# Image 1's six adding DMAs of a two-image Haar-convolution and channel-mixing kernel given to VectorE

## The chip, the cores and the metric

One Trainium2 chip, all 8 cores. Each core works on 2 of the 16 images by itself; no core waits for another. The time is the device time in microseconds (us) of the slowest core, the median over the runs shown.

## What is computed

The input is 16 images of 256 channels and 128x128 pixels, in float32. Two layers, each with a residual:

```
x = x + L0(gn(x))     # gn: group norm, 32 groups
x = x + L1(gn(x))     # L1: 1x1 convolution, W = softplus(P) * mask + eps * eye
# L0: the first 64 channels go through a Haar transform, a depthwise 3x3 convolution
#     of one band each and the inverse transform; the other 192 pass.
#     Then, for all channels: silu(y * scale + shift) with batch-norm constants
```

The second group norm needs the mean and the mean square of layer 0's result over a whole image before the first product of layer 1 can be formed.

## The kernel before, in words

A core holds an image as chunks of 128 partitions x 1024 words: parts a and d of 8 chunks each (channels 0 to 63 and 192 to 255, two row halves over the partitions) and part c of 16 chunks (channels 64 to 191). The order of every engine's work is written out by hand in the strings ACT_ORDER, DVE_ORDER, PE_ORDER, POOL_ORDER and SP_ORDER; `silu_c1 7` is step silu of part c of image 1, chunk 7. Each engine goes through its string in order, and a step that waits holds everything behind it on that engine.

Layer 0 of image 1 ends, for each chunk of part c, in three steps:

- `silu_c1 k` (ScalarE, line 678) writes silu(scale * x + shift) into one of three buffers `silu` (0 to 2, taken in turn in the order 0 9 1 5 8 7 4 2 13 14 6 10 12 3 11 15, the first of them in buffer 1) and sums it. It waits until the buffer's previous user is done (`wait_free`).
- the addition of the buffer onto the chunk in `xs_all`: `add_c1 k` on VectorE (line 984), or `copy_c1 k`, a DMA issued by GpSimd (POOL) that adds as it writes (line 781).
- `square_c1 k`, the sum of squares of the result, on ScalarE (line 702, into `junk`) or on VectorE (line 990, which writes its squares over the silu buffer).

Before the change chunks 7 2 6 12 3 11 of image 1 are added by DMA, and the other ten by VectorE. The squares of 4 13 14 15 11 3 are VectorE's.

While this goes on, TensorE forms layer 1 of image 0: per output tile e one half `product_t` (parts a and d, line 543) and one half `product_c` (part c, line 551), into a ring of three PSUM banks. `empty` moves a finished tile to a stage buffer with the bias (ScalarE line 731, VectorE line 1106), and SP stores it (line 462).

At the end of image 1's layer 0 stands a chain. `stats2_c1` (VectorE, lines 1007 to 1014) waits for all squares of part c; TensorE sums it over the groups (line 528); `weights_c1` (VectorE, lines 1034 to 1094, `rm_ready` at line 1068) makes part c's weights from it; `bias_sums1` (TensorE, line 534) and `product_c1 0` follow. `weights_ad1` has done the same for parts a and d before. Image 1's products use operands split in a high and a low part: `high1 j` (ScalarE, line 723) and `low1 j` (VectorE, line 1085). `high1 2` waits until every user of silu buffers 0 and 1 is done, since its tile overlaps them; on ScalarE `empty0 30 31` stand right behind it.

TensorE's order around it is `product_c0 29, result0 30, product_t0 31, product_t1 0, product_c0 31, stats2_c1 0, product_t1 1 2, bias_sums1 0, product_c1 0 1 2`. `product_t1 0` needs the bank that `empty0 29` (VectorE) frees, and `product_t1 1` the one that `empty0 30` frees.

Of the kernel before, what the change touches and what calls it, by code (L numbers as in the profile page):

```python
# [77 lines left out]
def steps(text):  # L78

    return [(name[:-1], int(name[-1]), int(k)) for name, *ks in map(str.split, text.split(",")) for k in ks]  # L80
# [29 lines left out]
    bn_d1 6 1, stats1 1, add_a1 3, scales1 1, bn_c1 0, add_a1 5, add_d1 5 0, empty0 11, add_d1 7 6, bn_c1 1,  # L110
    square_d1 6, add_d1 1, empty0 13 14, bn_c1 3, add_d1 2, add_a1 6, bn_c1 2 4 5 6 7 11 8, add_d1 4, empty0 18,
    add_d1 3, add_a1 7, bn_c1 9 10 13 12 15 14, stats1 2, scales1 2, stats2_ad1 0, add_c1 0 9 1, empty0 23,
    add_c1 5 8 4, empty0 24, square_c1 4, empty0 25 26, add_c1 13, square_c1 13, add_c1 14, square_c1 14, empty0
    27, low1 0, add_c1 10, weights_ad1 0, low1 1, empty0 29, add_c1 15, square_c1 15 11 3, stats2_c1 0, low1 2,
    weights_c1 0, low1 3, bias1 0, empty1 0, low1 4 5 6 7 8 9, empty1 6, low1 10 11 12 13, empty1 11, low1 14
    15, empty1 12, low1 16, empty1 14, low1 17 18 19 20, empty1 17, low1 21, empty1 18, low1 22 23, empty1 21,
    low1 24 25, empty1 23, low1 26 27 28 29, empty1 27, low1 30 31
""")

PE_ORDER = steps("""  # L120
# [12 lines left out]
""")  # L133

POOL_ORDER = steps("""
    vertical0 0 2 4 5 6 7, vertical1 0, copy_d0 3, vertical1 1 2 3 4 5, copy_c0 3 4, vertical1 6, copy_c0 5 2,
    copy_c1 7 2 6 12 3 11
""")


# [1079 lines left out]
```

## Time and profile before

| | |
|---|---|
| median of 3 runs | 343.47 us (343.09 to 344.0) |
| the profiled execution | 344.45 us |
| its span on the slowest core (core 3) | 342.6 us |
| spans of the eight cores | 333.8 to 342.6 us |
| TensorE, VectorE, ScalarE, GpSimd busy, share of the span | 88%, 77%, 66%, 11% |

The span runs from the first to the last instruction of a core; the profiled execution's own time is 1.85 us longer than its longest span. The busy shares are averages over stages that differ: loading and the statistics of the first image, the first image's products beside the second image's layer 0, and the second image's products at the end.

### The profile page before, as it was taken

What the parts mean: (1) busy time and instruction counts of PE and PEld (TensorE: products, weight loads), DVE (VectorE), ACT (ScalarE), POOL (GpSimd) and SP (SyncE); (2) the same over time, 40 slices, a digit from 0 to 9 for tenths busy, and PEclk for the clock granted to TensorE, in tenths of its full rate; (3) what the DMA queues carried; (4) which work ended last, traced back from release to release, by engine and by line L of the source; (5) the groups of instructions that cost most, each with busy time, mean ns of one, the idle gap of its engine ahead of it and who ended that gap; (6) DMA issues with size and microseconds to landing.
All of it is one profiled execution on the core that took longest, in us unless ns stands there. A gap on an engine that the chain in (4) does not pass through costs nothing.

```text
span 342.6 us, 3618 instructions; the slowest of 8 cores (333.8 to 342.6 us)
## 1 busy us (share of the span) xinstructions
PE 301.4 (88%) x1180; PEld 159.9 (47%) x1180; DVE 264.0 (77%) x503; ACT 227.5 (66%) x300; POOL 38.9 (11%) x44
## 2 busy tenths in 40 slices
PE   0198989639799899799999979999699999999994
PEld 0043434214344444244444323434477787777773
DVE  5798999999988995987679879999744645574640
ACT  4007996967999039629949869999646673634643
POOL 1362002465310000000000000122000000000000
PEclk9999999969989999899999998999899999999998
DMA  7999999982886736668879782989533543535354
GB/s 188 308 335 331 354 310 329 339 257 53 168 168 122 234 135 147 283 176 317 289 277 350 224 331 90 235 248 211 199 123 127 232 194 141 227 126 235 152 228 184
DMA packets 21155, 76.90 MB, mean 224 GB/s; under 512 B 2320, under 2 KB 3344, under 8 KB 20496
## 3 DMA queue, kind: packets, MB, share of 16 engines
q1 hardware_dynamic: 19552, 68.28, 56.4%
q0 software_dynamic: 1584, 8.39, 12.4%
q8 instruction: 9, 0.15, 0.2%
q14 instruction: 10, 0.08, 0.1%
HBM read 34.58 MB, written 33.55 MB: 199 GB/s over the span
## 4 chain that ended last, share of the span: by engine, by line
PE 56%; DVE 20%; DMA 13%; issue 5%; ACT 2%; POOL 1%; SPq 1%; ACTq 0%; DVEq 0%; POOLq 0%
PE mm L551 23%; PE mm L543 22%; DVE bnst L865 7%; DMA xs_all<-in_x 5%; PE mm L512 5%; DMA xs_all<-silu 5%; PE bias_scratch L492 4%; DMA out_x<-stage 3%; DVE xs_all L984 2%; DVE small_values L817 2%; ACT silu L678 2%; DVE xs_all L938 1%; DVE silu L990 1%; SPq L457 1%; PE bias_scratch L534 1%
## 5 line engine op out<-in xcount | busy, mean ns | idle before, releaser
L865 DVE BATCH_NORM_STATS2 bnst<-xs_all 128x6 f32<-128x512 f32 x100 | 62.1, 682 | 7.6 <-DMA xs_all<-in_x 7.5
L512 PE MATMUL mm<-xs_all,lhs 128*128 128x512 f32 x96 | 48.3, 658 | 17.6 <-DVE xs_all L938 17.6
L543 PE MATMUL mm<-xs_all,lhs 64*128 64x512 f32 x256 | 60.4, 612 | 0.8 <-ACT stage L731 0.6
L1085 DVE TENSOR_TENSOR parts<-xs_all,parts 128x1024 fp32r<-128x1024 f32 x32 | 38.4, 1221 | 20.8 <-ACT parts L723 20.6
L731 ACT ACTIVATE stage<-mm,small_values 128x1024 f32<-128x1024 f32 x26 | 28.8, 1108 | 32.7 <-PE mm L551 24.5
L702 ACT ACTIVATE junk<-xs_all 128x1024 fp8e4<-128x1024 f32 (+1 forms) x37 | 49.1, 1326 | 1.9 <-DVE xs_all L984 0.7
L543 PE MATMUL mm<-parts 64*128 64x512 f32 x384 | 48.8, 405 | 0.2 <-ACT xs_all L731 0.2
L551 PE MATMUL mm<-parts 128*128 128x512 f32 x192 | 46.5, 396 | 0.0
L723 ACT ACTIVATE parts<-xs_all 128x1024 fp32r<-128x1024 f32 x32 | 32.8, 1052 | 20.3 <-PE mm L551 13.9
L543 PEld LDWEIGHTS mm<-parts 64*128 64x128 f32 x384 | 36.9, 190 | 11.3 <-issue 2.1
L543 PEld LDWEIGHTS mm<-xs_all,lhs 64*128 64x128 f32 x256 | 24.0, 192 | 35.4 <-issue 33.0
L551 PEld LDWEIGHTS mm<-parts 128*128 128x128 f32 x192 | 35.3, 188 | 10.3 <-issue 2.5
L512 PEld LDWEIGHTS mm<-xs_all,lhs 128*128 128x128 f32 x96 | 19.7, 211 | 41.9 <-issue 41.9
L551 PE MATMUL mm<-xs_all,lhs 128*128 128x512 f32 x80 | 36.8, 610 | 2.1 <-DVE stage L1106 2.1
L1106 DVE TENSOR_SCALAR stage<-mm,small_values 128x1024 f32<-128x1024 f32 x18 | 23.1, 1283 | 18.4 <-PE mm L543 8.8
L678 ACT ACTIVATE silu<-xs_all,small_values 128x1024 f32<-128x1024 f32 (+1 forms) x26 | 33.7, 1296 | 3.5 <-DVE small_values L920 1.1
L731 ACT ACTIVATE xs_all<-mm,small_values 128x1024 f32<-128x1024 f32 x16 | 17.7, 1109 | 21.3 <-PE mm L551 13.7
L984 DVE TENSOR_TENSOR xs_all<-xs_all,silu 128x1024 f32<-128x1024 f32 (+1 forms) x19 | 24.0, 1277 | 3.7 <-ACT silu L678 3.7
L551 PEld LDWEIGHTS mm<-xs_all,lhs 128*128 128x128 f32 x80 | 14.6, 190 | 21.7 <-issue 18.8
L551 PE MATMUL mm<-last_c,lhs 128*128 128x512 f32 x48 | 24.4, 644 | 0.0
L512 PE MATMUL mm<-xs_all,u 128*128 128x512 f32 x48 | 21.9, 592 | 0.0
L694 ACT ACTIVATE junk<-xs_all 128x1024 fp8e4<-128x1024 f32 x8 | 8.4, 1056 | 19.9 <-DMA xs_all<-in_x 19.4
(129 smaller groups left out, 296.8 us busy)
## 6 DMA issues: line engine op xcount, KB each, us to landing
xs_all<-in_x SPq DMA_DIRECT2D x58, 512.0 KB, 13.0
out_x<-stage SPq DMA_DIRECT2D x44, 512.0 KB, 3.1
out_x<-xs_all SPq DMA_DIRECT2D x20, 512.0 KB, 2.8
last_c<-in_x SPq DMA_DIRECT2D x6, 512.0 KB, 19.5
xs_all<-stage POOLq DMA_DIRECT2D x3, 1024.0 KB, 7.0
xs_all<-silu POOLq DMA_DIRECT2D x6, 512.0 KB, 5.2
xs_all<-silu POOLq DMA_DIRECT2D x1, 1024.0 KB, 7.0
last_c<-silu POOLq DMA_DIRECT2D x1, 1024.0 KB, 7.0
```

The source lines that it names most:

```text
L492: last = pe.matmul(sums_bank(part), grp_half, chunk_of(part, 0, q)[:, h * HALF:(h + 1) * HALF], start=(of[0][2], 0) == (q, h), stop=(of[-1 ...
L512: last = pe.matmul(conv_bank(pb), tap_matrix(tap), cpad[:, pb * BROWS + dy:pb * BROWS + dy + BROWS, dx:dx + QW], start=tap == 0, stop=tap ...
L543: last = pe.matmul(buffer[:, a * HALF:(a + 1) * HALF], lhs_of[lanes, 1 + i, m * P:(m + 1) * P], chunk[lanes, :], start=first and i == 0, s ...
L551: last = pe.matmul(buffer[:, a * HALF:(a + 1) * HALF], lhs_of[:, 0, m * P:(m + 1) * P], chunk, start=first, stop=last_of_unit)
L678: act.activation(silu_unit(name, n, q), tile_of(part, n, q), ACT.Silu, scale=pas_s[:, n, part:part + 1], bias=pas_b[:, n, part:part + 1], ...
L702: act.activation(junk[:, 0:GRAIN[n] * CHUNK], x1, ACT.Square, saturate=False, accum_out=squares[:, n, column:column + 1]).then_inc(squared ...
L723: act.activation(in_two(high_tile(j)), halves(LAST, j)[0], ACT.Identity).then_inc(high_ready, 1)
L731: act.activation(stage_buffer(at), mm[at % RING][:, :], ACT.Identity, bias=bias[:, n, e % 2:e % 2 + 1]).then_inc(emptied_act, 1)
L865: last = dve.bn_stats(bnst[:, row + h, :], chunk_of(part, n, q)[:, h * HALF:(h + 1) * HALF])
L984: dve.tensor_tensor(x1, x1, silu_unit(name, n, k), ALU.add).then_inc(added_dve, 1)
L1085: dve.tensor_tensor(in_two(low_tile(j)), halves(LAST, j)[0], in_two(high_tile(j)), ALU.subtract) \
L1106: dve.tensor_scalar(stage_buffer(at), mm[at % RING][:, :], bias[:, n, e % 2:e % 2 + 1], None, ALU.add) \
```

## The change

In GpSimd's order the six adding DMAs of image 1 go. In VectorE's order six additions `add_c1` 7, 2, 6, 12, 3 and 11 come in. The order of all other steps, on every engine, is the same.

```
-    add_c1 5 8 4, empty0 24, square_c1 4, empty0 25 26, add_c1 13, square_c1 13, add_c1 14, square_c1 14, empty0
-    27, low1 0, add_c1 10, weights_ad1 0, low1 1, empty0 29, add_c1 15, square_c1 15 11 3, stats2_c1 0, low1 2,
-    weights_c1 0, low1 3, bias1 0, empty1 0, low1 4 5 6 7 8 9, ...
+    add_c1 5 8 7 4, empty0 24, add_c1 2, square_c1 4, empty0 25 26, add_c1 13, square_c1 13, add_c1 6 14,
+    square_c1 14, empty0 27, low1 0, add_c1 12 10, weights_ad1 0, add_c1 3 11, low1 1, empty0 29, add_c1 15,
+    square_c1 15 11 3, stats2_c1 0, low1 2, weights_c1 0, low1 3, bias1 0, empty1 0, low1 4 5 6 7 8 9, ...

 POOL_ORDER = steps("""
-    vertical0 0 2 4 5 6 7, vertical1 0, copy_d0 3, vertical1 1 2 3 4 5, copy_c0 3 4, vertical1 6, copy_c0 5 2,
-    copy_c1 7 2 6 12 3 11
+    vertical0 0 2 4 5 6 7, vertical1 0, copy_d0 3, vertical1 1 2 3 4 5, copy_c0 3 4, vertical1 6, copy_c0 5 2
```

What waited for one of the six DMAs (the chunk's square, the silu that takes the buffer next, `high1 2`) now waits for VectorE's addition, by the counter that the other additions use.

## Rows read from the trace of the kernel before

**Rows 1.** Chain that ended last, core 3, in time: start us, duration us, what.

```profile
235.01 5.98 DMA xs_all<-silu
...
243.40 1.11 ACT xs_all L731
```

**Rows 2.** Busy us of the engines in two stretches of core 3.

```profile
211.40:244.00 32.60, 29.04 (x100) 11.42 (x99) 29.94 (x55) 30.23 (x49) 5.19 (x6) 1.00 0.80 210
250.40:338.40 88.00, 87.94 (x542) 67.86 (x541) 45.62 (x39) 49.95 (x50) 0.00 (x0) 1.00 0.44 177
```

**Rows 3.** VectorE's timeline, core 3: start, duration, line; in brackets idle before.

```profile
215.26 1.23 DVE L984 TENSOR_TENSOR xs_all<-xs_all,silu 128x1024 f32<-128x1024 f32 x1 [0.27 <-ACT silu L678]
...
220.42 1.28 DVE L1106 TENSOR_SCALAR stage<-mm,small_values 128x1024 f32<-128x1024 f32 x1 [0.41 <-PE mm L543]
...
228.75 1.22 DVE L984 TENSOR_TENSOR xs_all<-xs_all,silu 128x1024 f32<-128x1024 f32 x1
229.89 0.15 DVE L1034 TENSOR_SCALAR small_values<-scratch 128x2 f32<-128x2 f32 x1
...
241.01 1.23 DVE L990 SCALAR_TENSOR_TENSOR silu<-xs_all 128x1024 f32<-128x1024 f32 x1 [1.25 <-DMA xs_all<-silu]
...
247.35 0.16 DVE L1068 TENSOR_TENSOR small_values<-small_values 128x1 f32<-128x1 f32 x1
```

**Rows 4.** ScalarE's timeline, core 3.

```profile
222.84 1.24 ACT L678 ACTIVATE silu<-xs_all,small_values 128x1024 f32<-128x1024 f32 x1 [0.72 <-DMA xs_all<-silu]
...
242.44 1.06 ACT L723 ACTIVATE parts<-xs_all 128x1024 fp32r<-128x1024 f32 x1 [0.84 <-DVE silu L990]
```

**Rows 5.** TensorE's timeline, core 3.

```profile
237.42 1.66 PE L543 MATMUL mm<-parts 64*128 64x512 f32 x12
239.01 1.98 PE L551 MATMUL mm<-last_c,lhs 128*128 128x512 f32 x4
244.00 0.38 PE L528 MATMUL scratch<-small_values,cn 128*128 128x2 f32 x2 [3.01 <-DVE small_values L1014]
244.55 4.61 PE L543 MATMUL mm<-parts 64*128 64x512 f32 x24 [0.17 <-ACT xs_all L731]
...
250.45 5.73 PE L551 MATMUL mm<-parts 128*128 128x512 f32 x24
```

**Rows 6.** TensorE's timeline, core 4, the same steps.

```profile
236.69 0.38 PE L528 MATMUL scratch<-small_values,cn 128*128 128x2 f32 x2 [3.01 <-DVE small_values L1014]
237.24 3.02 PE L543 MATMUL mm<-parts 64*128 64x512 f32 x24 [0.17 <-ACT xs_all L731]
...
241.62 1.64 PE L551 MATMUL mm<-parts 128*128 128x512 f32 x6
```

**Rows 7.** Stretches of 1 us, core 3; third number from the end: granted TensorE clock.

```profile
245.00:246.00 1.00, 1.00 (x8) 0.81 (x6) 0.83 (x7) 1.00 (x2) 0.00 (x0) 0.50 0.65 258
...
247.00:248.00 1.00, 1.00 (x8) 0.81 (x6) 0.90 (x5) 0.00 (x0) 0.00 (x0) 0.50 1.00 406
248.00:249.00 1.00, 1.00 (x10) 0.58 (x6) 0.88 (x3) 0.00 (x0) 0.00 (x0) 0.82 0.09 33
```

**Rows 8.** The same view, core 4, among the steps of rows 6.

```profile
238.00:239.00 1.00, 1.00 (x12) 0.79 (x10) 0.83 (x7) 1.00 (x2) 0.00 (x0) 1.00 0.94 377
```

**Rows 9.** VectorE's timeline on core 5: the square of chunk 11.

```profile
238.74 1.23 DVE L990 SCALAR_TENSOR_TENSOR silu<-xs_all 128x1024 f32<-128x1024 f32 x1 [2.37 <-DMA xs_all<-silu]
```

**Rows 10.** VectorE's timeline on core 6: the same square.

```profile
239.45 1.23 DVE L990 SCALAR_TENSOR_TENSOR silu<-xs_all 128x1024 f32<-128x1024 f32 x1 [0.40 <-DMA xs_all<-silu]
```

**Rows 11.** TensorE's timeline on core 6.

```profile
242.43 0.38 PE L528 MATMUL scratch<-small_values,cn 128*128 128x2 f32 x2 [2.16 <-DVE small_values L1014]
...
248.85 3.43 PE L551 MATMUL mm<-parts 128*128 128x512 f32 x14
```

**Rows 12.** Span and mean granted clock by core.

```profile
core 3: 342.6 us, clock 0.967
...
core 6: 341.2 us, clock 0.968
```

More of the change, by code:

```diff
@@ L112 @@
     add_d1 3, add_a1 7, bn_c1 9 10 13 12 15 14, stats1 2, scales1 2, stats2_ad1 0, add_c1 0 9 1, empty0 23,
-    add_c1 5 8 4, empty0 24, square_c1 4, empty0 25 26, add_c1 13, square_c1 13, add_c1 14, square_c1 14, empty0
-    27, low1 0, add_c1 10, weights_ad1 0, low1 1, empty0 29, add_c1 15, square_c1 15 11 3, stats2_c1 0, low1 2,
-    weights_c1 0, low1 3, bias1 0, empty1 0, low1 4 5 6 7 8 9, empty1 6, low1 10 11 12 13, empty1 11, low1 14
-    15, empty1 12, low1 16, empty1 14, low1 17 18 19 20, empty1 17, low1 21, empty1 18, low1 22 23, empty1 21,
-    low1 24 25, empty1 23, low1 26 27 28 29, empty1 27, low1 30 31
+    add_c1 5 8 7 4, empty0 24, add_c1 2, square_c1 4, empty0 25 26, add_c1 13, square_c1 13, add_c1 6 14,
+    square_c1 14, empty0 27, low1 0, add_c1 12 10, weights_ad1 0, add_c1 3 11, low1 1, empty0 29, add_c1 15,
+    square_c1 15 11 3, stats2_c1 0, low1 2, weights_c1 0, low1 3, bias1 0, empty1 0, low1 4 5 6 7 8 9, empty1 6,
+    low1 10 11 12 13, empty1 11, low1 14 15, empty1 12, low1 16, empty1 14, low1 17 18 19 20, empty1 17, low1
+    21, empty1 18, low1 22 23, empty1 21, low1 24 25, empty1 23, low1 26 27 28 29, empty1 27, low1 30 31
 """)
```

## The prediction

> **What bounds the kernel now.** I read the chain of waits first. Around the changed steps it does not run through TensorE: it goes through an adding DMA of 5.98 us, chunk 11's, which VectorE's square waits for, and from there through ScalarE's `empty0 30` [rows 1] into image 1's products. Next comes the table of stretches [rows 2]. From 211.4 to 244.0 us VectorE is busy for 29.94 of 32.60 us; this is the stretch in which the change puts six more instructions on it. From 250.4 us on TensorE is busy for 87.94 of 88.00 us. So whatever moves the start of image 1's `product_c1 0` (250.45 in [rows 5]) moves the end of the kernel by as much: no idle time behind it can take a delay back.
>
> Then I read VectorE's timeline for its idle time in the stretch. Besides gaps of hundredths there are three waits: 0.27 us before the addition of chunk 4, 0.41 before an `empty`, 1.25 before chunk 11's square [rows 3]. TensorE's timeline shows what hangs on VectorE: image 0's last product ends at 240.99 (239.01 + 1.98), TensorE stands until `stats2_c1` comes at 244.00, and its 24 matmuls from 244.55 on then take 4.61 us [rows 5]. The same 24 on core 4 take 3.02 [rows 6]. The granted clock explains the difference: on core 3 it is at half, 1.2 GHz, for three whole rows and part of the fourth, (1 - 0.82) / 0.5 = 0.36 us of it: about 3.4 us [rows 7]; on core 4 it stays at 1.00, 2.4 GHz [rows 8].
>
> **The change, part by part.** *What is removed.* Six DMA issues of GpSimd. Nothing is queued behind them there. Their bytes go from SBUF to SBUF; the loads of image 1 are all in by then (silu of its last part needs their statistics), so no load comes earlier for it, and the stores in this stretch are waited for by nobody on the chain. I count their traffic at nothing. What does count is who waited for the copies: the square of chunk 11 (1.25 us, VectorE), and on ScalarE the silu of chunk 6 (0.72, for chunk 2's copy [rows 4]) and of chunk 3. ScalarE's waits gain nothing here: at 242.44 it stands again, 0.84 us, for VectorE's square [rows 4]. It already runs ahead of VectorE.
>
> *What is added.* Six additions of 128x1024 on VectorE. One takes 1.22 us, but the next instruction starts 1.14 after it (228.75 to 229.89 [rows 3]), so an instruction that needn't wait costs its slot of 1.14: 6 x 1.14 = 6.84 us. The bounds are 1.14 and the whole 1.23 of [rows 9], 7.38 in all; I take 1.14, since each addition here has an unrelated instruction behind it.
>
> *What is taken back.* With work put ahead of them the three waits vanish. Chunk 7's addition stands ahead of chunk 4's (0.27), two additions stand ahead of the `empty` that waited 0.41, and chunk 11 is now added in VectorE's own order, well before its square. A wait that goes also gives back the 0.08 of overlap (1.22 - 1.14) that it had cost: 0.35 + 0.49 + 1.33 = 2.17 us. So `stats2_c1` comes 6.84 - 2.17 = 4.67 us later: TensorE's matmul for it goes from 244.00 to 248.67.
>
> The size of the last of these terms is where a page speaks against the trace. The copy of chunk 11 takes 5.98 us [rows 1]. The Trainium skill, DMA: Bandwidth & Descriptors, section Anatomy of one DMA, gives a DMA issued by GpSimd 2.0 us and its bytes at 436 GB/s: an estimate of 3.2 us for 512 KB. By that the copy would be in before VectorE gets to the square, the 1.33 would not be there to take back, and the sum would be 1.33 higher. The measured 5.98 decides for this execution.
>
> *New waits.* Each of the six additions waits for its silu. The tightest is chunk 12's: its silu needs the buffer that chunk 14's square frees, and between that square and the addition VectorE has `empty0 27` and `low1 0`. From the square's start that is at least three slots, 3.42 us, against a square of 1.23 [rows 9] and a silu of 1.24 [rows 4]: it holds by almost 1 us. The others have more: chunks 7 and 2 by ScalarE's unchanged start, chunk 6 three instructions, chunks 3 and 11 the whole of `weights_ad1`, which begins at 229.89 [rows 3]. I cost these at nothing; if the cover failed, each us of it would be a us for `stats2_c1`.
>
> *TensorE meanwhile.* Image 0's banks are freed up to 2.5 us later (two additions' slots ahead of `empty0 25 26`, three ahead of `empty0 27`, less the waits that vanish); what of that TensorE's ring of three doesn't take comes out of its 3.01 us of standing ahead of `stats2_c1` [rows 5]. But `product_t1 0` needs `empty0 29`, which is behind all six additions: it starts at 237.42 + 6.84 - 0.84 = 243.42 (the wait for chunk 11 comes only later), and with `product_c0 31` it takes 3.57 us (240.99 - 237.42 [rows 5]), to 246.99. TensorE has then stood for over 4 us ahead of it, so I expect the half clock in these two. The half-clock stretch of [rows 7], 3.4 us long, costs half of that, 1.7: they end at 248.7, when `stats2_c1` is due. That delay is therefore covered.
>
> *The chain behind it.* `high1 2` waits for chunk 11's square and `empty0 30` and `product_t1 1` follow, so they shift by the same 4.67, as do `weights_c1` and its split weights. What differs is the clock. With TensorE busy from 243.4 on, the half clock should be over when `product_t1 1 2` come. Then core 4's distance holds, 241.62 - 236.69 = 4.93 us from `stats2_c1` to `product_c1 0` [rows 6], in place of core 3's 250.45 - 244.00 = 6.45 [rows 5]. VectorE's weights allow it: `rm_ready` follows 247.35 - 244.00 = 3.35 after the matmul and the bias sums wait for that alone. So 1.52 us of clock loss is given back, and `product_c1 0` starts at 248.67 + 4.93 = 253.60: **3.15 us later**.
>
> *Other cores.* The end is set by the slowest core, and their waits for chunk 11's copy differ: 2.37 us on core 5 [rows 9], 0.40 on core 6 [rows 10]. Core 6 gets less back: 6.84 - (0.35 + 0.49 + 0.48) = 5.52, so its `product_c1 0` comes at 242.43 + 5.52 + 4.93 = 252.88, 4.03 after its 248.85 [rows 11]. Its span would be 341.2 + 4.0 = 345.2, core 3's 342.6 + 3.15 = 345.75 [rows 12]. Core 3 stays the slowest.
>
> **The sum.** Profiled execution: span 345.75 and 1.85 around it, 347.6 us against 344.45. On the median of 343.47 the same 3.15 us give **346.6 us**, 0.9% slower.
>
> **Rivals.**
>
> *The half clock stays.* TensorE again stands shortly before `product_t1 1`, and the clock is low there as before. Then all 4.67 us remain: 348.1. For it: core 3 and core 6 both lose clock right after `stats2_c1` (core 6 needs 6.42 us to `product_c1 0`). Against it: a wait of 4 us now lies ahead of two other products, and core 4 shows that it needn't hit.
>
> *The copies were quicker.* In the executions that make the median, VectorE of the slowest core hardly waits for chunk 11's copy. With no wait at all the term of 1.33 is gone: 3.15 + 1.33 = 4.5, 347.9. For it: core 6's 0.40. Against it: core 3 and core 5. This is also what the page's rule would give; core 3's row speaks against it.
>
> *In-order waits.* An addition finds its silu late, or the two late products at half clock run past `stats2_c1`. At a us or so: 4.7 and more, 348 to 349.
>
> *Not slower.* VectorE's wait for chunk 11's copy is what the change removes for good. In executions in which the copy lands later than here, the kernel before pays for it and the changed one does not. The price is one for one: the wait would have to be 1.33 + 3.15 = 4.5 us on the core that sets the end for no change at all, 3.5 to come within 0.3%. The longest that I saw is 2.37, and a 343.09 to 344.0 spread leaves little room for such a core. At 5 us the time would be 343.
>
> **How the numbers follow.** 0.3%, 1.0 us, is about what a measurement of this kernel can tell from no change. Chances: the sum as worked out 0.54 (own range 345.5 to 347.2: core 5's wait of 2.37 takes 1.04 more back, slots of 1.23 cost 0.54 more), the half clock 0.2, quicker copies 0.12, in-order waits 0.06, not slower 0.08, of which 0.05 lie within 0.3% and 0.03 are faster. Slower is thus 0.92. The range reaches from a little under the likeliest one's lower end to a little over the half-clock case: 345.2 to 348.6, which leaves out the last two cases, the slow end of the second and some of the first.
>
> **What would show it.** VectorE's timeline: sixteen additions of part c and no wait for a DMA, `stats2_c1`'s matmul at about 248.7 us if the additions begin when they did. TensorE: a wait of over 4 us ahead of `product_t1 0`, a short one ahead of `stats2_c1`, and 3.0 us, not 4.6, for the 24 matmuls behind it. From `product_c1 0` to the end the 88 us should be the same. It would be wrong if the additions show waits for ScalarE, if the clock is at half behind `stats2_c1`, or if the last 88 us change.

## The result, and the profile after

| | before | after |
|---|---|---|
| median | 343.74 us (343.09 to 344.63, 5 runs) | 346.79 us (345.66 to 350.14, 5 runs) |
| profiled execution, its longest span | 344.45, 342.6 (core 3) | 345.81, 343.7 (core 5) |

The ratio is 1.0128, with a 95% interval of 1.009 to 1.0167: the changed kernel is slower. (The quotient of the two medians alone is 1.0089.) The medians differ by 3.05 us, the forecast was 3.15 (346.6 us); 3.15 of 343.47 is 0.92%, just above the lower end of the interval. The same kernel run again beside other kernels gave 1.0113 (1.0082 to 1.0144).

The chain of waits through the stretch is now mostly VectorE's own: the adding DMA of [rows 1] is out of it, and so is every DMA between the first addition of part c and the end of image 1's layer 0. Three lines of it (start, duration, what):

```profile
205.86 2.48 DVE xs_all L983 x3
...
221.12 1.14 DVE xs_all L983
...
229.40 2.27 DVE xs_all L983 x2
```

(Lines of the code stand one lower than before: 983 for 984, and so on.) The table of stretches answers to [rows 2]; core 5's stretch begins 2 us earlier because its loads came earlier:

```profile
209.40:246.60 37.20, 29.31 (x94) 11.94 (x92) 36.50 (x62) 30.35 (x51) 0.00 (x0) 0.95 0.25 99
251.40:339.50 88.10, 87.99 (x543) 67.70 (x542) 46.70 (x41) 50.00 (x50) 0.00 (x0) 1.00 0.44 178
```

VectorE is busy for 36.50 of 37.20 us, where it was 29.94 of 32.60. The stretch of image 1's products is what it was, 88 us of TensorE without a gap. VectorE's timeline, core 5, answers to [rows 3]:

```profile
210.65 4.62 DVE L983 TENSOR_TENSOR xs_all<-xs_all,silu 128x1024 f32<-128x1024 f32 x4
...
218.66 2.47 DVE L1105 TENSOR_SCALAR stage<-mm,small_values 128x1024 f32<-128x1024 f32 x2
...
229.31 2.35 DVE L983 TENSOR_TENSOR xs_all<-xs_all,silu 128x1024 f32<-128x1024 f32 x2
...
243.63 1.22 DVE L989 SCALAR_TENSOR_TENSOR silu<-xs_all 128x1024 f32<-128x1024 f32 x1
```

None of the three waits of [rows 3] is left: four additions run in one go, two `empty`s in one go, and the square of chunk 11 has no bracket. Four additions in 4.62 us, one of them 1.21, are slots of (4.62 - 1.21) / 3 = 1.14. TensorE's timeline, core 5, answers to [rows 5]:

```profile
219.99 3.70 PE L550 MATMUL mm<-last_c,lhs 128*128 128x512 f32 x8 [1.35 <-DVE stage L1105]
...
234.96 1.99 PE L542 MATMUL mm<-xs_all,lhs 64*128 64x512 f32 x8 [1.89 <-ACT stage L730]
241.37 2.93 PE L542 MATMUL mm<-parts 64*128 64x512 f32 x12 [4.42 <-DVE stage L1105]
244.23 2.14 PE L550 MATMUL mm<-last_c,lhs 128*128 128x512 f32 x4
246.61 0.38 PE L527 MATMUL scratch<-small_values,cn 128*128 128x2 f32 x2 [0.24 <-DVE small_values L1013]
247.16 3.04 PE L542 MATMUL mm<-parts 64*128 64x512 f32 x24 [0.17 <-ACT xs_all L730]
...
251.53 5.73 PE L550 MATMUL mm<-parts 128*128 128x512 f32 x24
```

The wait of 3.01 us ahead of `stats2_c1` is 0.24 now. TensorE now stands at an earlier place, 4.42 us ahead of `product_t1 0`, and the 24 matmuls behind `stats2_c1` take 3.04 us, no longer 4.61. The granted clock by 1 us, core 5, shows why (compare [rows 7]):

```profile
241.00:242.00 1.00, 0.63 (x4) 0.53 (x6) 1.00 (x2) 0.00 (x0) 0.00 (x0) 0.59 0.00 0
242.00:243.00 1.00, 1.00 (x8) 0.80 (x6) 0.97 (x2) 0.00 (x0) 0.00 (x0) 0.50 0.87 352
...
244.00:245.00 1.00, 1.00 (x4) 0.54 (x3) 1.00 (x3) 0.00 (x0) 0.00 (x0) 0.71 0.00 0
245.00:246.00 1.00, 1.00 (x4) 0.30 (x2) 1.00 (x3) 0.95 (x1) 0.00 (x0) 1.00 0.00 0
...
248.00:249.00 1.00, 1.00 (x12) 0.88 (x10) 0.86 (x6) 1.00 (x2) 0.00 (x0) 1.00 1.01 397
```

TensorE works at 1.2 GHz from 241.2 to 244.6 us, on `product_t1 0` and the beginning of `product_c0 31`, and at 2.4 GHz when the products behind `stats2_c1` come. ScalarE now waits for VectorE; 4.15 us ahead of `high1 2` took the place of 0.84 [rows 4]:

```profile
223.56 1.24 ACT L677 ACTIVATE silu<-xs_all,small_values 128x1024 f32<-128x1024 f32 x1 [1.17 <-DVE silu L989]
...
245.05 1.06 ACT L722 ACTIVATE parts<-xs_all 128x1024 fp32r<-128x1024 f32 x1 [4.15 <-DVE silu L989]
```

Two distances take the different loading times of the cores out of the comparison. D1 runs from the start of the first addition of part c on VectorE to `stats2_c1`'s matmul; D2 from there to `product_c1 0`. On core 3 before they are 244.00 - 207.68 = 36.32 and 6.45, on core 5 after 246.61 - 205.86 = 40.75 and 4.92. On all eight cores after, D1 + D2 lies between 45.67 and 46.07 us; before it lay between 40.74 and 43.75. From `product_c1 0` to the end it is 92.1 to 92.4 us on all sixteen.

### The profile page after: what moved, and what is told of

It reads as the page before. It is cut to its first block, busy times and chain, and to the rows that moved or that the text cites. A ratio compares the mean times of both kernels' runs of the same rounds, so it can differ in the third digit from the quotient of the medians.

```text
span 343.7 us, 3618 instructions; the slowest of 8 cores (339.4 to 343.7 us)
## 1 busy us (share of the span) xinstructions
PE 298.3 (87%) x1180; PEld 158.6 (46%) x1180; DVE 270.1 (79%) x509; ACT 227.5 (66%) x300; POOL 33.7 (10%) x38
## 4 chain that ended last, share of the span: by engine, by line
PE 50%; DVE 32%; DMA 8%; issue 5%; ACT 2%; POOL 1%; SPq 1%; DVEq 0%; ACTq 0%; POOLq 0%
PE mm L550 22%; PE mm L542 18%; DVE bnst L864 8%; DVE xs_all L983 7%; DMA xs_all<-in_x 5%; PE mm L511 5%; PE bias_scratch L491 4%; DMA out_x<-stage 3%; DVE silu L989 2%; DVE small_values L816 2%; DVE stage L1105 2%; DVE xs_all L977 1%; DVE xs_all L937 1%; ACT silu L677 1%; SPq L456 1%
## 5 line engine op out<-in xcount | busy, mean ns | idle before, releaser
L542 PE MATMUL mm<-xs_all,lhs 64*128 64x512 f32 x256 | 59.3, 602 | 2.1 <-ACT stage L730 1.9
L983 DVE TENSOR_TENSOR xs_all<-xs_all,silu 128x1024 f32<-128x1024 f32 (+1 forms) x25 | 30.8, 1259 | 3.3 <-ACT silu L677 3.3
L550 PE MATMUL mm<-last_c,lhs 128*128 128x512 f32 x48 | 23.1, 615 | 1.4 <-DVE stage L1105 1.4
```

The source lines that it names most:

```text
L542: last = pe.matmul(buffer[:, a * HALF:(a + 1) * HALF], lhs_of[lanes, 1 + i, m * P:(m + 1) * P], chunk[lanes, :], start=first and i == 0, s ...
L550: last = pe.matmul(buffer[:, a * HALF:(a + 1) * HALF], lhs_of[:, 0, m * P:(m + 1) * P], chunk, start=first, stop=last_of_unit)
L983: dve.tensor_tensor(x1, x1, silu_unit(name, n, k), ALU.add).then_inc(added_dve, 1)
```

## The experiments

Every kernel below computes the same result. "before" in each comparison was run beside it on the same chip. Distances are medians over the eight cores of the profiled execution, in us.

| kernel | ratio to before (95%) | D1 | D2 | D1 + D2 | from there to the end |
|---|---|---|---|---|---|
| before | 1 | 36.04 | 6.45 | 42.49 | 92.2 |
| the change | 1.0128 (1.009 to 1.0167) | 40.76 | 4.92 | 45.68 | 92.1 |
| the change, again | 1.0113 (1.0082 to 1.0144) | 41.28 | 4.55 | 45.81 | 92.2 |
| chunk 11 alone | 0.9991 (0.9961 to 1.0021) | 35.83 | 6.42 | 42.25 | 92.3 |
| chunks 7, 2, 6 | 1.0044 (1.0021 to 1.0067) | 38.01 | 4.92 | 42.98 | 92.3 |
| chunks 12, 3, 11 | 1.0054 (1.002 to 1.0087) | 38.46 | 4.92 | 43.38 | 92.3 |
| copies kept, six slots added | 1.0102 (1.0055 to 1.0149) | 41.03 | 4.84 | 45.87 | 92.3 |
| the change, `empty0 29` early | 1.0192 (1.0154 to 1.023) | 40.77 | 6.96 | 47.73 | 92.2 |
| the change, four squares to ScalarE | 1.0083 (1.0052 to 1.0114) | 38.27 | 5.62 | 45.06 | 92.2 |
| before, `product_t1 1` ahead | 1.0042 (1.0018 to 1.0065) | 36.35 | 6.18 | 41.83 | 94.8 |
| the change, `product_t1 1` ahead | 1.0188 (1.0156 to 1.022) | 43.21 | 4.36 | 47.64 | 93.7 |
| balanced | 1.0011 (0.9976 to 1.0045) | 35.19 | 6.65 | 41.88 | 92.3 |

The theory under test: the change costs VectorE slots in the stretch that sets `stats2_c1`, less the waits that it removes, less the half clock that moves off the products behind. The rivals: the copies themselves slow the engines; TensorE's late products are what costs; the clock plays no part.

**Chunk 11 alone.**

```
+ weights_ad1 0, add_c1 11, low1 1, empty0 29       (VectorE)
- copy_c1 7 2 6 12 3 11
+ copy_c1 7 2 6 12 3                                 (GpSimd)
```

> The kernel before, with chunk 11 alone (the last copy) added by VectorE where the change adds it; the other five stay adding DMAs. Measure: the distance D1 from the first addition of part c to stats2_c1's matmul, core by core; before it is 35.46 to 36.76 us over the eight cores, median 36.0. Theory (a slot of 1.14 less the wait that it removes): the wait for chunk 11's copy (0.40 to 2.37 us by core) is gone, so D1 is 35.4 to 36.2 on every core, and the time is that of the kernel before within 0.5%. Rival (an addition costs its slot and nothing comes back, the wait moves to another copy): D1 37.2, time 1.1 us more.

D1 is 35.43 to 36.12 us on the eight cores and the time is the same. On core 5, which had waited longest for the copy [rows 9], the three squares run in one go; two of them:

```profile
237.34 1.22 DVE L990 SCALAR_TENSOR_TENSOR silu<-xs_all 128x1024 f32<-128x1024 f32 x1
...
238.49 1.22 DVE L990 SCALAR_TENSOR_TENSOR silu<-xs_all 128x1024 f32<-128x1024 f32 x1
```

One slot is paid by one wait. The addition that replaces the last copy is free; that the other five are not, the next two runs show.

**The two halves.** The early three keep `copy_c1 12 3 11`, the late three `copy_c1 7 2 6`:

```
early:  add_c1 5 8 7 4, empty0 24, add_c1 2, ... add_c1 6 14, ... low1 0, add_c1 10, weights_ad1 0, low1 1
late:   add_c1 5 8 4, empty0 24, ... add_c1 14, ... low1 0, add_c1 12 10, weights_ad1 0, add_c1 3 11, low1 1
```

> The change for chunks 7, 2 and 6 only; 12, 3 and 11 stay adding DMAs. Theory: three slots less than after the change, D1 40.75 - 3 x 1.14 = 37.3 us, up to 37.8 where chunk 11's copy is late; so the first three additions cost 1.3 us against the kernel before and the last three 3.4. Time 0 to 2.5 us over the kernel before, by the clock behind stats2_c1 (4.9 or 6.45 us from there to product_c1 0). Rival (what costs is TensorE's late product_t1 0, not VectorE's count): D1 stays near 40 us or falls to 36, out of line with the slots.

> The other half of the change: chunks 12, 3 and 11 by VectorE, 7, 2 and 6 by DMA. Theory: three slots, 3.42 us, less the wait for chunk 11's copy with its overlap (0.48 to 2.45 us by core); the waits of 0.27 and 0.41 us stay. D1 37.7 to 38.4 us on every core, against 35.5 to 36.8 before and 37.8 to 38.3 with the early three; the two halves together then cost less than the whole (40.75), since only one wait for a DMA is there to pay. Rival (it matters which chunks: the late ones stand nearer to stats2_c1): D1 over 39 us.

Measured 38.01 (37.77 to 38.26) and 38.46 us (six cores from 38.37 to 38.51, two at 39.3 and 39.4, where `product_t1 0` and `product_c0 31` took 6.1 and 6.3 us behind a stall and TensorE came late to `stats2_c1`). The order of the two is as expected and both are a little over what was expected, the early three by up to 0.5: VectorE still waits for chunk 11's copy there on six of eight cores, as on core 4:

```profile
242.85 1.23 DVE L989 SCALAR_TENSOR_TENSOR silu<-xs_all 128x1024 f32<-128x1024 f32 x1 [0.43 <-DMA xs_all<-silu]
```

Three slots put the square about 3 us later and the wait is only cut: on this core the copy starts 28.7 us after the first addition (27.3 on core 3 before, 235.01 - 207.68), ScalarE having waited for VectorE's squares, and is in 6.6 us after that. The halves cost 1.97 and 2.42 us of D1, together 4.39 against 4.72 for the whole. But for those two cores neither half comes near the 39 us of the rival: which chunks they are hardly matters, slots count.

**Copies kept, six slots added.** Six additions whose result nobody reads, at the places of the change, with all six copies left in (`spare1` is the new step):

```
add_c1 5 8, spare1 0, add_c1 4, empty0 24, spare1 1, square_c1 4, ... square_c1 13, spare1 2, add_c1 14,
... low1 0, spare1 3, add_c1 10, weights_ad1 0, spare1 4 5, low1 1
```

> The kernel before with its six adding DMAs kept, and six additions more of the same size on VectorE at the places where the change has its own; they add two finished chunks and write the sum, as 8-bit values, where nobody reads it. The output is that of the kernel before. Theory (VectorE's slots are what costs; the copies cost nothing but the waits for them): as after the change, D1 40.8 us, time 3 to 4.5 us over the kernel before. Rival (the copies' traffic or GpSimd's descriptor writing slows the engines, so that taking them away gave something back): D1 over 41.3 us and the time over that of the changed kernel.

As the theory said: D1 is 40.87 to 41.63 on seven cores (on the eighth `empty0 23` waited 1.24 us for TensorE), and the time is that of the changed kernel within the intervals. Core 4:

```profile
246.62 0.38 PE L529 MATMUL scratch<-small_values,cn 128*128 128x2 f32 x2 [0.40 <-DVE small_values L1015]
```

It is 40.88 after its first addition. Two cores are over the rival's 41.3 (41.44 and 41.63), but so are four of the eight cores of the repeated change, which has no such copies. Doing the copies in addition to the slots costs nothing that these intervals can tell, so giving them up gives nothing but their waits. That rival falls, as far as some 0.4% of the time can show it.

**The change with `empty0 29` early.**

```
- weights_ad1 0, add_c1 3 11, low1 1, empty0 29, add_c1 15
+ weights_ad1 0, empty0 29, add_c1 3 11, low1 1, add_c1 15
```

> The changed kernel with empty0 29 moved ahead of the additions of chunks 3 and 11: the same work for VectorE, but TensorE gets product_t1 0 and product_c0 31 over early and then stands for about 5 us right before stats2_c1. Theory (half the clock's loss was given back because TensorE's wait moved): D1 stays 40.75 us, the half clock falls behind stats2_c1 again, D2 (from there to product_c1 0) goes from 4.92 to about 6.45 us, and the time is about 1.5 us above that of the changed kernel. Rival (the clock plays no part; TensorE's late products were a loss): the time stays or falls.

The median D1 is the change's to a hundredth, 40.77. D2 goes from 4.92 to 6.96 (6.17 to 7.35 by core), and the time to 1.0192. TensorE on core 4, and the clock behind:

```profile
239.05 2.07 PE L542 MATMUL mm<-parts 64*128 64x512 f32 x12
241.05 1.98 PE L550 MATMUL mm<-last_c,lhs 128*128 128x512 f32 x4
247.70 0.59 PE L527 MATMUL scratch<-small_values,cn 128*128 128x2 f32 x2 [4.67 <-DVE small_values L1013]
248.25 5.49 PE L542 MATMUL mm<-parts 64*128 64x512 f32 x24
```

```profile
247.00:248.00 1.00, 0.30 (x2) 0.30 (x2) 0.93 (x7) 1.00 (x2) 0.00 (x0) 0.50 0.00 0
...
252.00:253.00 1.00, 1.00 (x8) 0.81 (x6) 0.93 (x3) 0.00 (x0) 0.00 (x0) 0.50 0.06 25
253.00:254.00 1.00, 1.00 (x7) 0.35 (x6) 0.66 (x1) 0.00 (x0) 0.00 (x0) 0.67 0.01 4
```

The same instructions on VectorE, TensorE's two products earlier: and the half clock comes back on the products behind `stats2_c1`, on this core for over 6 us in place of 3.4, so the loss is 2.0 us and not the 1.5 that I had put down. The clock does play a part, and against this order the late `product_t1 0` of the changed kernel is no loss: it keeps the half clock off the chain.

**The change with four squares on ScalarE.** Chunks 13, 14, 3 and 11; `square_c1 13` and `14` behind silus 10 and 12, `3 11` behind `square_c1 6`.

> The changed kernel with the squares of chunks 13, 14, 3 and 11 moved from VectorE to ScalarE, which stood for 4.15 us ahead of high1 2. Theory (VectorE's slots set stats2_c1): four slots of 1.15 come back less what ScalarE is then late, D1 about 36.8 us, D2 5.0 to 6.8 (empty0 30 comes right behind ScalarE's squares), so the time is from that of the kernel before to 1.5 us above it. Rival (the change's cost isn't VectorE's count of instructions in this stretch): no gain over the changed kernel.

Right in direction, short in size: D1 falls by 2.5 us, not 4. And most of that is lost again behind `stats2_c1`: D2 is 5.36 to 7.46 us by core, as `empty0 30` stands behind ScalarE's squares and the 24 matmuls run at half clock on three cores, so D1 + D2 falls by 0.6 to 0.7 only. The time, 1.0083, is over the 1.5 us expected, and its interval overlaps the changed kernel's: no gain is shown. On core 4 VectorE is done early and waits for ScalarE, whose squares follow each other at 1.24 us (237.74 to 238.98), where I had counted their 1.04 to 1.06:

```profile
240.16 0.17 DVE L1009 TENSOR_REDUCE small_values<-squares 128x1 f32<-128x16 f32 x1 [1.49 <-ACT junk L698]
```

```profile
237.74 1.06 ACT L698 ACTIVATE junk<-xs_all 128x1024 fp8e4<-128x1024 f32 x1
...
238.98 1.06 ACT L698 ACTIVATE junk<-xs_all 128x1024 fp8e4<-128x1024 f32 x1
```

**`product_t1 1` ahead of `stats2_c1`**, in the kernel before and in the changed one:

```
- product_t1 0, product_c0 31, stats2_c1 0, product_t1 1 2                    (TensorE)
+ product_t1 0, product_c0 31, product_t1 1, stats2_c1 0, product_t1 2
- silu_c1 15, square_c1 12 10 1 6, high1 2, empty0 30 31                      (ScalarE)
+ silu_c1 15, empty0 30, square_c1 12 10 1 6, high1 2, empty0 31
```

> The kernel before with product_t1 1 put ahead of stats2_c1 in TensorE's order and empty0 30 ahead of ScalarE's last squares: TensorE works where it stood for 3 us. Theory: D1 stays 36.0 us; TensorE has one product less behind stats2_c1, so D2 falls from 6.45 to about 4.9 us, where VectorE's weights_c1 sets it (lhs_ready comes 4.83 us after the matmul); time 1.5 us below the kernel before. Rival (the half clock moves on to the product that is left): D2 5.5 us, time 1 us below.

> The same two moves in the changed kernel. Theory: D2 is already at VectorE's weights_c1 there, 4.9 us, so nothing comes of it: the time of the changed kernel within 0.3%. Rival (TensorE's work behind stats2_c1 sets D2): 1.4 us less.

Both theories missed. In the kernel before, three cores got the 4.9 us of D2, and one of them (core 7) lost the clock later, with 93.8 us from `product_c1 0` to the end; the other five lost it for far longer. TensorE on core 4, and its clock:

```profile
242.15 0.38 PE L526 MATMUL scratch<-small_values,cn 128*128 128x2 f32 x2 [2.20 <-DVE small_values L1012]
243.37 2.48 PE L541 MATMUL mm<-parts 64*128 64x512 f32 x12 [0.84 <-DVE parts L1083]
245.79 2.72 PE L532 MATMUL bias_scratch<-small_values,wt 128*128 128x1 f32 x12
248.37 8.00 PE L549 MATMUL mm<-parts 128*128 128x512 f32 x22
```

```profile
244.00:245.00 1.00, 1.00 (x8) 0.94 (x6) 0.86 (x6) 0.00 (x0) 0.00 (x0) 0.50 0.75 307
...
253.00:254.00 1.00, 1.00 (x3) 0.77 (x3) 0.00 (x0) 0.13 (x1) 0.00 (x0) 0.50 0.56 229
```

At half clock for all ten rows from 244 to 254: `product_c1` runs in it, and from its start to the end the median is 94.8 us in place of 92.2. On core 5 the granted clock stays at 1.00, 2.4 GHz, throughout:

```profile
244.00:245.00 1.00, 1.00 (x10) 0.96 (x10) 0.93 (x3) 0.00 (x0) 0.00 (x0) 1.00 0.00 0
```

In the changed kernel TensorE was late already: `product_t1 1` now delays `stats2_c1` itself (D1 43.21). There too the clock falls a second time: on six cores it is 93.7 to 93.9 us from `product_c1 0` to the end, and core 0 is granted 0.50 in the rows from 249 to 252.

**Balanced**, meant to beat both kernels: only chunk 11 by VectorE, behind `empty0 29`; `square_c1 3` at the end of ScalarE's squares; `empty0 30` ahead of `high1 2`.

> A version meant to beat both kernels: only chunk 11 goes to VectorE, behind empty0 29; chunk 3's square goes to the end of ScalarE's squares; empty0 30 moves ahead of high1 2. Theory (VectorE's count sets stats2_c1 until ScalarE's squares do): D1 about 35.2 us, D2 5.9 to 6.5 since product_t1 2 waits for high1 2 and low1 2, the time 0 to 1.5 us below the kernel before. Rival (TensorE now stands several times for a short while, and the half clock reaches into product_c1 as it did with the filled order): from product_c1 0 to the end 94 to 95 us in place of 92.2, and no gain or a loss of up to 1.5 us.

D1 is 35.19, as expected; D2 is 6.65, a little over. On cores 5 and 7, at full clock, `product_t1 2` waits 0.63 and 0.64 us for `low1 2`, and the bias sums another 0.69 for `weights_c1`, which VectorE does behind `low1 2`; on five cores the 24 matmuls run in part at half clock and D2 is 6.6 to 7.0. The eighth, core 2, is the rival's case: half clock for about 10 us and into `product_c1`, D2 8.34 and 94.0 us from there to the end, and with 344.3 us it was the slowest core of its execution. What the median core gains, 0.6 us of D1 + D2, is less than the comparison can tell (0.9976 to 1.0045). No version here beats the kernel before.

## Why the prediction came out, step by step

*Slots less waits.* The step holds: D1 was to be 36.32 + 4.67 = 40.99 on core 3's reckoning and is 40.75 on core 5. Most of the 0.24 is a fourth wait that I had passed over: `empty0 23` came 3.76 us after the first addition before (211.44 - 207.68) and 3.59 after (209.45 - 205.86). Core 5 had neither this wait nor the 0.41 before, and by the sum with its own two waits (0.27 and 2.37, each with its 0.08) D1 grows there by 6.84 - 0.35 - 2.45 = 4.04 us; it grew from 36.76 to 40.75, 3.99. The slot of 1.14 stands, and the last copy's wait was real: the run with chunk 11 alone shows an addition paid by it. By the Trainium skill's figure (DMA: Bandwidth & Descriptors, Anatomy of one DMA) the copy would be in after an estimated 3.2 us and nothing would wait. Measured, chunk 11's copy took 5.94 to 6.78 us on the eight cores before, and all of them waited for it, 0.40 to 2.37 us.

*The clock given back.* Before, seven of eight cores lost 1.5 to 2.1 us behind `stats2_c1`; after, none does, in either profiled execution. That was the step with the largest doubt (0.2 for the rival), and the run with `empty0 29` early tests it by itself. The cover that I had worked out for the two products at half clock, an end at 248.7 against 248.67, did not hold everywhere: on core 5 they take 5.0 us, where the sum had 5.3, and TensorE still waits 0.24 us for `stats2_c1`; on three of eight cores, and on six in the repeat, they end after it is ready and delay it. Core 3, with D1 41.54, has no wait in brackets there:

```profile
243.63 0.28 PE L527 MATMUL scratch<-small_values,cn 128*128 128x2 f32 x2
```

This is the case of the rival "in-order waits", but not at its price of a us or so: D2 is 4.53 on that core, since `product_t1 1` no longer waits, and D1 + D2 is over the other cores' 45.68 by 0.4 us at most (0.6 in the repeat). So the repeat's D1 of 41.28 and D2 of 4.55 miss the 40.75 and 4.9 that were expected of it, and their sum does not.

*The chain behind.* 4.92 us, as core 4 had shown before; from there to the end nothing changed.

*What missed.* Core 3 did not stay the slowest, and the profiled execution took 345.81 us, not 347.6: its latest first addition is at 205.86 us, before at 207.68. That is loading, which differs from run to run and which the change does not touch: VectorE's last statistics of image 1 wait for a load on both (until 199.50 and 197.69 us), and the first addition follows 8.18 and 8.17 us later. I had carried one execution's loading into the sum. I said that what TensorE's ring doesn't take of the later `empty`s comes out of its standing; it does, but with two waits, 1.35 and 1.89 us, that I had not sized (the second was 0.56 on core 3 before). That the difference of the two medians agrees with the forecast to 0.1 us is in part luck: the five times of the changed kernel lie between 345.66 and 350.14. And in most runs the ratio lies somewhat above what the median D1 + D2 gives (1.0128 against 3.19 / 343.7 = 0.9%; 1.0044 against 0.1% for the early three); the slowest of eight cores need not be the median core. What the rest is stays open.

## What to carry to other kernels

A transfer that is moved onto an engine costs that engine's slot in the stretch where it is full, and gives back only the waits for it that were last: read those one by one, for a single replaced copy can be free while the next five are not. When a delay moves a stall, ask at which products the clock will be low afterwards: here a stall of 4.4 us ahead of work with slack was 2.0 us cheaper than one of 4.7 us right ahead of the chain. And filling a stall with a little work is no gain by itself.

## What was not expected of the hardware

- Stalls of the same lengths can cost the clock or not. With `product_t1 1` ahead in the kernel before, core 1 stood 0.42, 1.48 and 0.84 us, with products between, and then worked at half clock for about 10 us; core 5 stood 0.34, 1.48 and 0.84 us and stayed at 2.4 GHz. Likewise both cores of [rows 5] and [rows 6] stood 3.01 us, and only core 3 lost the clock. After the single stall of 4.42 us it was low for 3.4. What decides between such cores no run here shows.
- ScalarE's squares into the same buffer, one behind the other, start every 1.24 us (237.74 to 238.98 in the run with four squares on ScalarE, core 4), though each is busy for 1.06: in this kernel each waits for the one before. Where an instruction of another kind follows the square, it starts 1.04 us after it (227.35 to 228.39 there).
- An adding DMA of 512 KB from SBUF to SBUF took 5.98 us for chunk 11 on core 3 (4.6 to 6.8 for all six on all cores), where VectorE adds the same chunk in 1.22; it is worth its length only where nothing waits for it.
